# Router rows of nine token pairs transposed on the vector engine, list scatters and expert loads put in another order, in a one-core GNN and mixture-of-experts kernel

**Profiler page.** The page is one execution under the profiler, slowest core; times in us unless marked ns, Lnnn a source line. Parts: engine busy times, 40 slices in busy tenths (PEclk is TensorE's granted clock), DMA queues, the critical chain, the costliest instruction groups (busy, mean ns, idle before and its releaser), DMA issues.

```text
span 1301.7 us, 22530 instructions
## 1 busy us (share of the span) xinstructions
PE 1275.9 (98%) x7435; PEld 1109.5 (85%) x7435; DVE 890.7 (68%) x1622; ACT 731.9 (56%) x1180; POOL 569.2 (44%) x641
## 2 busy tenths in 40 slices
PE   6999999999999999999999999999999999999997
PEld 5888888888888888878888898998899998888996
DVE  6555455554455544566776877988879789797985
ACT  6888742322323323233653776767667766776863
POOL 3334232211222112223433564766657665675751
PEclk9999999999999999999999999999999999999999
DMA  9999955444554444547734867566672786862331
GB/s 353 404 384 394 322 194 144 106 120 119 134 140 116 109 130 125 137 114 226 228 51 117 271 178 213 157 175 201 189 191 61 197 256 171 272 187 56 65 63 27
DMA packets 146517, 231.01 MB, mean 177 GB/s; under 512 B 39520, under 2 KB 78176, under 8 KB 146448
## 3 DMA queue, kind: packets, MB, share of 16 engines
q1 hardware_dynamic: 122016, 175.54, 43.7%
q0 software_dynamic: 24432, 54.59, 17.1%
HBM read 257.83 MB, written 30.96 MB: 222 GB/s over the span
## 4 chain that ended last, share of the span: by engine, by line
PE 89%; DVE 4%; issue 2%; DMA 2%; POOL 1%; ACT 1%; SPq 0%; POOLq 0%; DVEq 0%; ACTq 0%
PE bank L1520 29%; PE bank L1522 28%; PE bank L1521 28%; POOL x_g L726 1%; PE bank L1557 1%; PE bank L1578 1%; PE bank L1529 1%; DMA row_in<-adj_in 1%; DMA w_raw<-we_in 1%; DMA x_g<-xln,row_x 0%; DVE w_lo L1269 0%; PE bank L1671 0%; DVE h_lo L1314 0%; POOL out_rows L813 0%; ACT w_hi L969 0%
## 5 line engine op out<-in xcount | busy, mean ns | idle before, releaser
L1520 PE MATMUL bank<-zs,a_hi 128*128 128x512 f32 x676 | 268.2, 397 | 0.7 <-DVE a_lo L1105 0.7
L1522 PE MATMUL bank<-zs,a_lo 128*128 128x512 f32 x676 | 264.1, 391 | 0.0
L1521 PE MATMUL bank<-zs,a_hi 128*128 128x512 f32 x676 | 263.2, 389 | 0.0
L726 POOL DMA_INDIRECT x_g<-xln,row_x x196 | 226.9, 1158 | 75.1 <-issue 49.3
L1520 PE MATMUL bank<-xe_hi,w_hi 128*128 128x256 f32 x832 | 232.4, 279 | 1.0 <-DVE xe_lo L1282 0.6
L1522 PE MATMUL bank<-xe_hi,w_lo 128*128 128x256 f32 x832 | 229.9, 276 | 0.0
L1521 PE MATMUL bank<-xe_lo,w_hi 128*128 128x256 f32 x832 | 229.9, 276 | 0.0
L1105 DVE TENSOR_TENSOR a_lo<-a_raw,a_hi 128x512 fp32r<-128x512 f32 (+1 forms) x182 | 116.9, 648 | 123.0 <-ACT a_hi L944 122.1
L944 ACT ACTIVATE a_hi<-a_raw 128x512 fp32r<-128x512 f32 (+1 forms) x182 | 108.6, 597 | 154.7 <-PE bank L1522 137.6
L1520 PE MATMUL bank<-w_hi,h_hi 128*128 128x512 f32 x472 | 185.9, 394 | 2.8 <-DVE h_lo L1314 2.8
L979 ACT ACTIVATE w_hi<-w_raw 128x1024 fp32r<-128x1024 f32 x124 | 129.6, 1059 | 99.8 <-PE bank L1522 93.3
(11 more groups left out here) (224 smaller groups left out, 2291.6 us busy)
## 6 DMA issues: line engine op xcount, KB each, us to landing
w_raw<-we_in SPq DMA_DIRECT2D x248, 512.0 KB
row_in<-adj_in SPq DMA_DIRECT2D x52, 832.0 KB, 6.9
a_raw<-adj_t_in SPq DMA_DIRECT2D x156, 256.0 KB, 3.1
x_in<-x_in SPq DMA_DIRECT2D x52, 256.0 KB, 4.8
be_sb<-be_in POOLq DMA_DIRECT2D x31, 256.0 KB, 6.1
out_rows<-x_in POOLq DMA_DIRECT2D x26, 256.0 KB, 4.0
xln<-x_n POOLq DMA_DIRECT2D x26, 256.0 KB, 4.7
a_raw<-adj_t_in SPq DMA_DIRECT2D x26, 128.0 KB, 3.8
```

The costliest lines, as they stand in the source:

```text
L726: pool.indirect_dma_start(out=x_g[:, b, jj, g * PW:(g + 1) * PW], out_offset=None, in_=xln_part[:, :], in_offset=bass.IndirectOffsetOnAxis ...
L1520: pe.matmul(dst, a_h, b_h, start=start, stop=False)
L1521: pe.matmul(dst, a_h, b_l, start=False, stop=False)
L1522: return pe.matmul(dst, a_l, b_h, start=False, stop=stop)
```

**Timings so far.**

| | us |
|---|---|
| median of three runs | 1306.09 (1303.27 to 1306.94) |
| the profiled execution, its own time | 1303.33 |
| its span, first to last instruction | 1301.7 |
| PE busy in the span | 1275.9 |
| first pass, up to about | 620 |

**Computes.**

```python
x = x + elu(((A * dinv[:, None] * dinv[None, :]) @ layernorm(x)) @ w)   # A = adj + I, dinv = rsqrt(row sums)
xf = layernorm(x)                                     # (3327, 512)
gate = softmax(relu(xf @ gw1 + gb1) @ gw2 + gb2)      # gw1 (512, 256), gw2 (256, 8)
top_w, top_idx = top_k(gate, 2); top_w = softmax(top_w)
for e in range(8):                                    # we1 (8, 512, 1024), we2 (8, 1024, 512)
    out += combine[:, e:e + 1] * (gelu(xf @ we1[e] + be1[e]) @ we2[e] + be2[e])
x = x + out
```

**Change tried.**

1. Pairs 0 to 8 (`TURNED` = 9) are no longer transposed by PE. ACT stores their rows `x_n` to `xln` (`store_turned`), reads them back in four DMAs of 32 partitions each so that the blocks lie in the right places (`load_turned`, into `x_p`), and DVE transposes 32x32 blocks straight into the bank BG (`turn_x`). They have a table of their own, `STAGE_TURNED`, with gate, logits and ranks two units later, in odd pairs three. Pairs 9 to 12 stay on PE, which reads their rows with a stride of four so that the layout is the same; `gw1` is loaded to match.
2. POOL no longer stores those rows, and scatters the lists of such a pair behind the deviations (`norm2`) of the next one.
3. The first load of early expert weights stands four units later (`w1_from`). In a step, the loads of the first weights stand ahead of the next step's row list.
4. On DVE, `slots(LAST)` stands ahead of a weight split, and `schedule_small` is cut in two, with the last rest of the GELU (`h_rest(two, 3)`) between.

```diff
         x_g = at("x_g", [P, 2, SJ, D], F32)
+        x_p = over("x_p", [P, 2, D], F32, nt_at)
...
+        TURNED = KNOWN[0] - 1
...
         STAGE = {"neg": 0, "elu0": 1, "elu1": 2, "norm0": 2, "norm1": 3, "xt0": 4, "xt1": 5,
                  "gate": 7, "logit": 9, "rank": 11}
+        STAGE_TURNED = {**STAGE, "store0": 3, "store1": 4, "back0": 5, "back1": 6, "turn0": 6, "xt0": 7, "turn1": 7, "xt1": 8, "gate": 9, "logit": 11, "rank": 13}
 
         def stage_at(p, name):
-            return pair_at[p] + int(STAGE[name] * spread[p])
+            if p >= TURNED:
+                return pair_at[p] + int(STAGE[name] * spread[p])
+            return pair_at[p] + STAGE_TURNED[name] + (p % 2 if name in ("gate", "logit", "rank") else 0)
...
                 for name, fn in stages:
+                    if name not in STAGE and p >= TURNED:
+                        continue
                     found.setdefault(stage_at(p, name) + shift, []).append((fn, p))
...
-            sp.dma_start(gw1_raw[:, :, :], gw1.rearrange("(c p) n -> p c n", p=P)).then_inc(gw1_ld, 16)
+            sp.dma_start(gw1_raw[:, :, :], gw1.rearrange("(p c) n -> p c n", p=P)).then_inc(gw1_ld, 16)
             post = events([("elu0", load_pair_x)], RING, N_PAIR)
-            w1_from = last_unit(NCH - 2) + 1 + w1_tile + RING
+            w1_from = last_unit(NCH - 2) + 1 + w1_tile + 2 * RING
...
             def step_loads(st, prev, nxt=None):
-                if nxt is not None:
-                    if not isinstance(st.n, int) or st.n + 1 - LISTS >= EARLY:
-                        sp.wait_ge(landed, st.n - 1)
-                    load_list(nxt)
                 ex = sp.value_load(sched[0:1, st.n, 1:2], min_val=0, max_val=E - 1)
                 new = sp.value_load(sched[0:1, st.n, 2:3], min_val=0, max_val=1)
                 for m in range(4):
                     sp.wait_ge(w1_lo_done, 4 * prev.set + m + 1)
                     load_weights(ex, new, m, we1, w1_raw, w1_ld)
+                if nxt is not None:
+                    if not isinstance(st.n, int) or st.n + 1 - LISTS >= EARLY:
+                        sp.wait_ge(landed, st.n - 1)
+                    load_list(nxt)
                 sp.wait_ge(gelu_done, HC * prev.n)
...
+                pool.wait_ge(xt_ready, 2 * TURNED)
                 for q in range(2):
-                    pool.wait_ge(xln_st[q], 16 * LAST)
+                    pool.wait_ge(xt_st[q], 16 * TURNED)
+                    pool.wait_ge(xln_st[q], 16 * (LAST - TURNED))
...
+                if p >= TURNED:
+                    work.append((stage_at(p, "xt0") + REACT - 1, 3, store_rows, (p, 0)))
+                    work.append((stage_at(p, "xt1") + REACT - 1, 3, store_rows, (p, 1)))
+                at_list = stage_at(p, "rank") if p >= TURNED else max(stage_at(p, "rank"), stage_at(p + 1, "norm1"))
+                work.append((at_list + REACT, 4, scatter_lists, (p,)))
...
+            def store_turned(p, q):
+                t = 2 * p + q
+                act.wait_ge(xl_done, t + 1)
+                act.dma_start(xln[t * P:(t + 1) * P, :], x_n[:, q, :]).then_inc(xt_st[q], 16)
+
+            def load_turned(p, q):
+
+                t = 2 * p + q
+                act.wait_ge(xt_st[q], 16 * (p + 1))
+                if p > 0:
+                    act.wait_ge(xt_ready, t - 1)
+                for b in range(PLANES):
+                    act.dma_start(x_p[b * PP:(b + 1) * PP, q, :].rearrange("y (g w) -> y g w", g=PLANES),
+                                  xln[t * P:(t + 1) * P, b * PW:(b + 1) * PW]
+                                  .rearrange("(g y) w -> y g w", y=PP)).then_inc(xp_ld[q], 16)
...
+                           ("store0", lambda p: store_turned(p, 0)), ("store1", lambda p: store_turned(p, 1)),
+                           ("back0", lambda p: load_turned(p, 0)), ("back1", lambda p: load_turned(p, 1)),
...
+                if p > TURNED:
+                    dve.wait_ge(xln_st[q], 16 * (p - TURNED))
+                elif p > 0:
+                    dve.wait_ge(xt_st[q], 16 * p)
...
+            def turn_x(p, q):
+
+                t = 2 * p + q
+                dve.wait_ge(xp_ld[q], 16 * PLANES * (p + 1))
+                if t == 0:
+                    dve.wait_ge(nt_lo_done, NT)
+                else:
+                    dve.wait_ge(xt_lo_done, t)
+                if p > 0:
+                    dve.wait_ge(g_done, GC * p)
+                dve.transpose(bank[BG][:, :].rearrange("p (c g y) -> p g c y", c=DC, g=PLANES),
+                              x_p[:, q, :].rearrange("p (g x c) -> p g c x", g=PLANES, c=DC)).then_inc(xt_ready, 1)
...
+                           ("turn0", lambda p: turn_x(p, 0)), ("xt0", lambda p: xt_rest(p, 0)),
+                           ("turn1", lambda p: turn_x(p, 1)), ("xt1", lambda p: xt_rest(p, 1)),
...
-            def schedule_small():
+            def schedule_odd():
...
+            def schedule_small():
+
...
                 h_rest(one, m)
-                w1_rest(two, m)
                 if m == 1:
                     slots(LAST)
+                w1_rest(two, m)
...
             h_rest(two, 2)
+            schedule_odd()
+            h_rest(two, 3)
             schedule_small()
-            h_rest(two, 3)
             xe_rest(three)
...
             def transpose_x(p, q):
                 t = 2 * p + q
+                if p < TURNED:
+                    return
                 pe.wait_ge(xl_done, t + 1)
...
+                if t == 2 * LAST:
                     pe.wait_ge(bank_read, NT)
                 else:
                     pe.wait_ge(xt_lo_done, t)
-                if p > 0:
-                    pe.wait_ge(g_done, GC * p)
+                pe.wait_ge(g_done, GC * p)
                 for d in range(DC):
-                    last = pe.transpose(bank[router_bank(p)][:, d * P:(d + 1) * P], x_n[:, q, d * P:(d + 1) * P],
-                                        ident[:, :])
+                    last = pe.transpose(bank[router_bank(p)][:, d * P:(d + 1) * P], x_n[:, q, d:D:DC], ident[:, :])
                 last.then_inc(xt_ready, 1)
```

More of the change, by code:

```diff
@@ L340, in build @@
         xln_st = [sem(f"xln_st{i}") for i in range(2)]
+        xt_st = [sem(f"xt_st{i}") for i in range(2)]
+        xp_ld = [sem(f"xp_ld{i}") for i in range(2)]
         xt_ready = sem("xt_ready")
@@ L793, in _ @@
                 work.append((stage_at(p, "norm1") + REACT, 2, norm2, (p, 1)))
-                work.append((stage_at(p, "xt0") + REACT - 1, 3, store_rows, (p, 0)))
-                work.append((stage_at(p, "xt1") + REACT - 1, 3, store_rows, (p, 1)))
-                work.append((stage_at(p, "rank") + REACT, 4, scatter_lists, (p,)))
+                if p >= TURNED:
[3 more added lines that the diff above has]
+                work.append((at_list + REACT, 4, scatter_lists, (p,)))
                 if p == KNOWN[0] - 1:
@@ L827, in _ @@
             for q in range(2):
-                pool.wait_ge(xln_st[q], 16 * N_PAIR)
+                pool.wait_ge(xln_st[q], 16 * (N_PAIR - TURNED))
             for s in range(PICK, EARLY):
@@ L1136, in norm @@
                 dve.wait_ge(mv2_done, t + 1)
-                if p > 0:
-                    dve.wait_ge(xln_st[q], 16 * p)
+                if p > TURNED:
+                    dve.wait_ge(xln_st[q], 16 * (p - TURNED))
+                elif p > 0:
+                    dve.wait_ge(xt_st[q], 16 * p)
                 dve.tensor_scalar(x_n[:, q, :], x_in[:, q, :], mv2[:, q, 0:1], rstd2[:, q, :],
                                   ALU.subtract, ALU.mult).then_inc(xl_done, 1)
+            def turn_x(p, q):
[9 more added lines that the diff above has]
+                              x_p[:, q, :].rearrange("p (g x c) -> p g c x", g=PLANES, c=DC)).then_inc(xt_ready, 1)
             def xt_rest(p, q):
@@ L1223, in _ @@
                            ("norm0", lambda p: norm(p, 0)), ("norm1", lambda p: norm(p, 1)),
-                           ("xt0", lambda p: xt_rest(p, 0)), ("xt1", lambda p: xt_rest(p, 1)),
+                           ("turn0", lambda p: turn_x(p, 0)), ("xt0", lambda p: xt_rest(p, 0)),
+                           ("turn1", lambda p: turn_x(p, 1)), ("xt1", lambda p: xt_rest(p, 1)),
                            ("logit", experts), ("rank", slots)], REACT)
@@ L1546, in transpose_x @@
                 t = 2 * p + q
+                if p < TURNED:
+                    return
                 pe.wait_ge(xl_done, t + 1)
-                if t == 0:
-                    pe.wait_ge(nt_lo_done, NT)
-                elif t == 2 * LAST:
+                if t == 2 * LAST:
                     pe.wait_ge(bank_read, NT)
```

**After the run.** The kernel now needs 1.1% less time.

| | before | after |
|---|---|---|
| median of 4 runs each, us | 1306.51 (1303.27 to 1308.72) | 1291.24 (1290.92 to 1292.66) |
| ratio | | 0.9885 [0.9867, 0.9903] |
| profiled execution: own time, span | 1303.33, 1301.7 | 1291.28, 1289.2 |

What follows compares the result with a forecast made beforehand. The prediction took PE's list of instructions plus a few short waits as the bound. Terms -7.9 + 0.8 + 0.3 - 0.4 - 0.9 - 1.5 - 0.8 = -10.4 us led to 1294 us, 8 in 10 within 1288 to 1301.

Steps and rivals of the forecast that it cites:

- The transposes: First pass, PE: 18 tiles of nine pairs no longer transposed there, 0.44 us a tile, -7.9 us.
- Strided transposes and pair 9: Eight tiles still on PE read with a stride, +0.8 us; pair 9's rows late behind the ranks, +0.3 us.
- The slack at the gate: Router gate, pair 4's second tile: rows ready 1.2 to 5.0 us before PE needs them, costed at nothing.
- the gate is somewhat late: Rival, chance 0.10: landings a little over 4.7 us delay five even pairs' gates, taking back 2.5 to 5; 1297 to 1301 us.
- POOL's later scatters cost nothing: First pass: POOL is busy 84 of 360 us and no list is read before the early list; 0 us.
- The last chunk: PE's 1.8 us wait near 583 goes with later early weights, but one near 588 replaces it; -0.4 us.
- `slots(LAST)` -0.9 and `schedule_small` -1.5: DVE's order around the schedule: PE's wait for the last pair's slots goes, -0.9; its 1.6 GELU wait goes, -1.5 us.
- Weights ahead of lists: Second pass: weight loads no longer queue behind the list's DMAs, shortening PE's late waits; bounds 0 and -1.2, taken -0.8 us.
- The sum: Whole kernel: all terms together -10.4 us on the profiled execution's 1303.3, giving 1292.9; median forecast 1294 us.
- everything goes: Rival, chance 0.07: strided reads free, the 1.8 wait and both second-pass waits gone; -13.4, about 1290 to 1292 us.

Runs made afterwards that it cites:

- e4: Changed kernel with the early expert weights' loads four units earlier again, as before the change; 1294.81 us, ratio 0.9917 to the kernel before.
- e16: Changed kernel timed again without any edit, on a third chip; 1293.73 us (1292.15 to 1297.23), ratio 0.9914 to the kernel before.
- e3: Changed kernel with the row list ahead of the first weights again; 1295.46 us, ratio 0.9924 to the kernel before.
- e8: Changed kernel with the list ahead of the weights only in the first step after the early ones; 1298.75 us, ratio 0.9952 to the kernel before.
- e9: Kernel e1, but with the list scatters behind the next pair's deviations; 1302.59 us, ratio 0.9978 to the kernel before.
- e10: Changed kernel with only the turned pairs' list scatters put back to the pair's own `rank` stage; 1304.00 us, ratio 0.9980 to the kernel before.
- e1: Changed kernel with parts 3 and 4 undone and list scatters at the pair's own `rank` stage; 1303.41 us, ratio 0.9984 to the kernel before.
- e13: Changed kernel with the turned tiles' read-back issued by SP in place of ACT; 1296.22 us, ratio 0.9930 to the kernel before.
- e14: Changed kernel with turns, `xt` copies, gate, logit and rank of turned pairs one unit later; 1296.82 us, ratio 0.9926 to the kernel before.
- e2: Kernel before with parts 3 and 4 of the change only; 1299.53 us, ratio 0.9957 to the kernel before.
- e17: Changed kernel with the read-back in whole rows, 2 KB pieces instead of 512 B, scrambling router rows; 1299.59 us, ratio 0.9957 to the kernel before.
- e11: Changed kernel with only gate, logit and rank of the turned pairs one unit later (10, 12, 14); 1303.39 us, ratio 0.9976 to the kernel before.

**Why the prediction was right, and where not.**

- **The transposes, -7.9: right.** Chunks with four turned tiles each gain 1.88 to 2.01 us in the profile after, 0.48 a tile against 0.44.
- **Strided transposes and pair 9, +0.8 and +0.3: about twice too high.** Starts of the strided transposes lie 0.120 us apart, those of before 0.108; three such distances and the step behind them make some 0.05 a tile, 0.4 for eight. The chunk with one turned and one strided pair gains 0.62 where two turned tiles give 0.96, so pair 9's lateness and its two strided tiles cost 0.34.
- **The slack at the gate, "1.2 to 5.0 us", cost nothing: this step failed, though the result hid it.** What was left was 0.1 to 2.6 us, for two reasons. The second tile's read-back lands after 5.05, above the bound of 4.7, while its store lands after 3.7, inside the bounds. And the gate stands nearer behind `x_n` than the sum had it, 14.35 us in even pairs instead of 15.2: the ranks of an odd pair, three units later, now stand ahead of the ELU of the next even pair as well, whose `x_n` comes 0.8 us later in PE's units than before. In odd pairs it comes 3.4 to 3.6 us later, where at most 2.7 was expected. In five further traces with the same code up to the last chunk the mean round trip is longer than 13.64, gates wait, and from unit 26 to 156 the gain is smaller than 8.35: e4 13.98 and 6.8, e16 13.99 and 5.8, e3 14.11 and 6.2, e8 14.32 and 5.6, e9 14.65 and 3.0. In these five nearly all of the longer round trip is the second tile's read-back (5.3 to 6.0 after its last issue); the store lands alike in all (3.6 to 3.8). The rival *the gate is somewhat late* is what these show.
- **"POOL's later scatters cost nothing": this step failed.** They were costed as work that POOL has time for. Their place decides: ahead of the deviations they cost 5.3 us (e10 against e8), by two delays together: `x_n` comes 0.4 to 1.7 us later, and the store behind them lands late, so that ACT stands still for it with `a_hi` behind. Where they stand now they lie beside the read-back and make it late. The first is shown by the runs, the second by the landings of e1, e10 and pair 0.
- **The last chunk, -0.4: mis-sized.** 1.62; e4 brings the wait back in full. The wait that was argued to come near 588 did not: ACT still waits 3.2 us for a block there, and PE is not held. Later in that chunk 1.2 were given back (`mask`, 0.6, among them); e13 and e14 do not give them back, so that part varies.
- **`slots(LAST)` -0.9 and `schedule_small` -1.5: right.** 1.0 and 1.7; e2 has 1.1 and 1.7, e1 and e9, without these edits, 0.2 at most.
- **Weights ahead of lists, -0.8: mis-sized, at two places.** Both late waits go, 0.77 and 1.08. And 1.0 is lost between steps 3 and 4, which was not foreseen: part of it is PE's wait for a gather (`x_g<-xln,list_r`). In other traces of that order it is 0.0 to 0.5, in e3 with the lists first 0.0. Its cause is open, after e8.
- **The sum** of -10.4 met -12.5 of span. More than forecast came from tiles, strides and pair 9 together (1.6), the last chunk (1.2), the late waits of the second pass (1.0), DVE's two orders (0.3) and the first chunk (0.5); 1.2 and 1.0 were given back in the two places named, and 0.3 at the end. The forecast for the median, 1294, lies just above the kernel's two timings, 1291.2 and 1293.7. The first of these is the time of the rival *everything goes* (1290 to 1292), and most of what that rival names did come: 1.62 of the 1.8, both late waits, strides at half their price. That the sum still came out near on the first timing is partly luck, since of the six traces with this code up to the last chunk the first has the largest gain there, 8.35 where the others have 3.0 to 6.8.

What stays open: why the second tile's read-back of the same code lands later on one chip than on another (e8 and e17, 1298.75 and 1299.59 on one; the changed kernel itself was not timed there), and how the time from `x_n` to the gate could be made shorter; e11, e13 and e14 were tries, and each was slower.

**What to carry to other kernels.**

When work leaves the bottleneck engine by way of a store and a read-back, ask what else is in flight at that moment and on which in-order queue the result is waited for, and give the deadline the longest landing of that company, not the median of a landing elsewhere. A transfer that nobody waits for, such as a scatter, still has a price by its place: in front of the work behind it in its engine's order, and beside the transfers that somebody does wait for. And a gain that leaves 0.1 us in hand should be timed on more than one chip before it is believed to the microsecond.

**What the runs showed of the hardware.**

- A read-back of 64 KB landed in 2.9 us (median) without list scatters beside it and in 5.2 with them; in pieces of 2 KB it was 5.1, no better than in pieces of 512 B. The Trainium skill, page "DMA: Bandwidth & Descriptors", section "Queues, rings and completion order", says that a DMA engine takes turns between the queues that have work for it, a packet at a time. That agrees with landings that depend on the company; no run here shows the order of the packets.
- A store of 256 KB issued by ACT landed in 2.1 us for the first tile of a pair, 3.7 for the second, and in 6.2 (median) beside the scatters of e10. The same store issued by POOL in the kernel before took 4.7, but at another moment and in other company.
- The granted clock fell to its lower level (1.2 GHz) for 3.4 us behind a wait of PE of 2.49 us in e11 and one of 1.95 in e14. It did not behind one of 2.11 in e9.
- A block transpose of 128x512 from SBUF into PSUM took DVE 1.09 us, against 1.05 estimated.
